# Shared experts computed in the dense expert stage, and VectorE's side work in attention cut into short pieces

## What was changed

The computation of the shared experts leaves the attention block. For batches 6 and 7 it becomes the first two of now 66 dense steps: the shared weights stand in for an expert pair, and a factor 0.5 for the gates. For batches 0 to 5 it is laid between the dense steps, one batch to 12 steps, in the two PSUM banks of the sparse stage's transposes; the first gathered row of a tile waits until its batch has been added. There are six gather buffers in place of four, and the first tile is added from step 6 on, not 8. In attention, VectorE's side work, so far several operations behind one maximum, is cut at more units: one to three operations each. The router's normalisation statistics, top 8, mask, gates and slots come later by up to some ten units, and ScalarE's exponential for the router moves from unit 13 of the first step to unit 1 of the second.

```diff
-                            if isinstance(b, int) and b == B - 1:
-                                shared_up(0)
-                                shared_up(1)
...
-            def shared_up(b):
-                if b >= 2:
...
             run(pe, step, first)
-
-            pe.wait_ge(z2c_ready, 2 * B)
-            for b in range(2, B):
-                shared_down(b - 2)
-                shared_up(b)
-            shared_down(B - 2)
-            shared_down(B - 1)
...
                             act.activation(Z2[:, b], z2c[:], ACT.Copy).then_inc(z2c_ready, 1)
-                        if (g, u) == (0, 13):
+                        if (g, u) == (1, 1):
                             act.wait_ge(shifted_ready, b + 1)
                             act.activation(prob[:], prob[:], ACT.Exp).then_inc(prob_exp, 1)
...
             run(act, step, first)
-            act.wait_ge(pv_done, 4 * QT * B)
-            for b in range(B):
-                act.wait_ge(sh_mm, b + 1)
-                if b >= 2:
-                    act.wait_ge(sh_hid, b - 1)
-                act.activation(act_g[:, b % 2, :], (ps_m, ps_e)[b % 2][0][:], ACT.Silu).then_inc(sh_gated, 1)
...
                 else:
-                    pool.wait_ge(rows_out, b + 1).then_inc(pool_passed, 1)
+                    pool.wait_ge(r_chain, r_count(b, 8)).then_inc(pool_passed, 1)
                     pool.tensor_tensor(picks[:, b, :, 1, :], gate[:], Mv[:], ALU.mult).then_inc(picks_kept, 1)
...
-                    if u == 3 and has(t, g, "Mprev"):
-                        split_rows(mn)
-                    if u == 10 and has(t, g, "Xprev"):
-                        if pg == 0 and not (isinstance(t, int) and pb == 0):
+                    if u in (3, 4) and has(t, g, "Mprev"):
+                        split_rows(mn, u - 3)
+                    if u in (10, 11, 12) and has(t, g, "Xprev"):
+                        if u == 10 and pg == 0 and not (isinstance(t, int) and pb == 0):
                             dve.wait_ge(t_turned, pb)
-                        output(pn, pg)
+                        output(pn, pg, u - 10)
                     b = t + 1
                     if has(t, g, "F"):
-                        if (g, u) == (0, 5):
-                            stats(b)
+                        if g == 0 and u in (5, 6, 7):
+                            stats(b, u - 5)
...
+                        if (g, u) == (3, 15):
                             dve.wait_ge(h2_ready, b + 1)
-                            for q in range(QT):
+                            for q in (0, 1):
+                                dve.bn_stats(tstats[:, q, :], h2c[:, q, :])
+                    b = t - 2
+                    if has(t, g, "R"):
+                        if (g, u) == (0, 0):
+                            for q in (2, 3):
                                 last = dve.bn_stats(tstats[:, q, :], h2c[:, q, :])
                             last.then_inc(t_chain, 1)
+                        if (g, u) == (0, 1):
                             dve.wait_ge(t_chain, 3 * b + 3).then_inc(dve_passed, 1)
                             for q in range(QT):
                                 last = dve.bn_aggr(tmv[:, q, :], tstats[:, q, :])
                             last.then_inc(t_var, 1)
...
-                        if (g, u) == (0, 11):
+                        if (g, u) == (0, 12):
                             dve.wait_ge(logit_done, b + 1)
                             dve.tensor_tensor(logit[:, :, 0:E], psC[:, 0:QT * E].rearrange("p (q e) -> p q e", q=QT),
                                               rbias[:].unsqueeze(1).to_broadcast([P, QT, E]), ALU.add
                                               ).then_inc(r_chain, 1)
+                        if (g, u) == (0, 13):
                             dve.wait_ge(r_chain, r_count(b, 1)).then_inc(dve_passed, 1)
-                            for q in range(QT):
+                            for q in (0, 1):
+                                dve.max(top[:, q, :], logit[:, q, 0:E])
+                        if (g, u) == (0, 14):
+                            for q in (2, 3):
                                 last = dve.max(top[:, q, :], logit[:, q, 0:E])
                             last.then_inc(r_chain, 1)
-                        if (g, u) == (0, 12):
+                        if (g, u) == (0, 15):
                             dve.wait_ge(r_chain, r_count(b, 2)).then_inc(dve_passed, 1)
-                            first = top[:, :, 0:1]
-                            dve.tensor_tensor(prob[:, :, E:E + 8], top[:], first.to_broadcast([P, QT, 8]), ALU.subtract)
-                            dve.tensor_tensor(prob[:, :, 0:E], logit[:, :, 0:E], first.to_broadcast([P, QT, E]),
+                            greatest = top[:, :, 0:1]
+                            dve.tensor_tensor(prob[:, :, E:E + 8], top[:], greatest.to_broadcast([P, QT, 8]),
+                                              ALU.subtract)
+                            dve.tensor_tensor(prob[:, :, 0:E], logit[:, :, 0:E], greatest.to_broadcast([P, QT, E]),
                                               ALU.subtract).then_inc(shifted_ready, 1)
+                        if (g, u) == (1, 0):
                             dve.wait_ge(shifted_ready, b + 1).then_inc(dve_passed, 1)
                             dve.memset(top[:, :, TOPK:8], UNPICKED).then_inc(r_chain, 1)
-                        if (g, u) == (0, 13):
                             dve.wait_ge(r_chain, r_count(b, 3)).then_inc(dve_passed, 1)
-                            for q in range(QT):
+                            for q in (0, 1):
+                                dve.match_replace(repl[:, q, :], top[:, q, :], logit[:, q, :], TAKEN)
+                        if (g, u) == (1, 1):
+                            for q in (2, 3):
                                 last = dve.match_replace(repl[:, q, :], top[:, q, :], logit[:, q, :], TAKEN)
                             last.then_inc(r_chain, 1)
-                        if (g, u) == (0, 14):
+                        if (g, u) == (1, 2):
                             dve.wait_ge(r_chain, r_count(b, 4))
                             dve.wait_ge(macc_ready, b + 1)
                             dve.tensor_tensor(M[:], repl[:, :, 0:E], logit[:, :, 0:E], ALU.not_equal
                                               ).then_inc(mask_ready, 1)
-                        if (g, u) == (1, 0):
+                        rank = psC[:, 0:QT * E].rearrange("p (q e) -> p q e", q=QT)
+                        if (g, u) == (1, 5):
+                            dve.wait_ge(rank_done, b + 1)
+                            if not (isinstance(b, int) and b == 0):
+                                dve.wait_ge(picks_kept, b)
+                            kept = dve.scalar_tensor_tensor(out=Mv[:], in0=rank, scalar=float(CAP), in1=M[:],
+                                                            op0=ALU.is_lt, op1=ALU.mult)
+                            if not routed_to_slots(b):
+                                kept.then_inc(rows_out, 1)
+                        if (g, u) == (1, 6) and routed_to_slots(b):
+                            dve.tensor_tensor(slot1[:], rank, base1[:].unsqueeze(1).to_broadcast([P, QT, E]),
+                                              ALU.add).then_inc(rows_out, 1)
+                        if (g, u) == (1, 7):
                             dve.wait_ge(prob_exp, b + 1)
                             dve.tensor_reduce(lsum[:], prob[:, :, 0:E], AX.X, ALU.add)
                             dve.tensor_reduce(gsum[:], prob[:, :, E:E + TOPK], AX.X, ALU.add).then_inc(r_chain, 1)
-                        if (g, u) == (1, 1):
+                        if (g, u) == (1, 8):
...
-                        if (g, u) == (1, 2):
+                        if (g, u) == (1, 9):
...
-                            dve.wait_ge(r_chain, r_count(b, 8))
-                        if (g, u) == (1, 6):
-                            dve.wait_ge(rank_done, b + 1)
-                            rank = psC[:, 0:QT * E].rearrange("p (q e) -> p q e", q=QT)
-
-                            kept = dve.scalar_tensor_tensor(out=Mv[:], in0=rank, scalar=float(CAP), in1=M[:],
-                                                            op0=ALU.is_lt, op1=ALU.mult)
-                            if not routed_to_slots(b):
-                                kept.then_inc(rows_out, 1)
-                                continue
-                            dve.tensor_tensor(slot1[:], rank, base1[:].unsqueeze(1).to_broadcast([P, QT, E]),
-                                              ALU.add).then_inc(rows_out, 1)
+                        if (g, u) == (1, 13) and routed_to_slots(b):
                             dve.wait_ge(rows_out, b + 1)
                             dve.tensor_tensor(slot1[:], slot1[:], Mv[:], ALU.mult).then_inc(r_chain, 1)
+                        if (g, u) == (1, 14) and routed_to_slots(b):
                             dve.wait_ge(r_chain, r_count(b, 9)).then_inc(dve_passed, 1)
```

(166 more changed lines are left out.)

38 lines of the change are left out of this document (10 added, 28 removed).

## The program it belongs to

```python
h = tower(x)                                   # 8 layers of two convolutions, 8 batches x 512 tokens x 128
h = h + attention(layernorm(h))                # differential attention, 8 heads, two softmax maps each, group norm
def ffn(x):                                    # x = layernorm(h)
    router_logits = einsum('bsd,ed->bse', x, router_w) + bias          # 64 experts, top 6
    hg = einsum('bsd,efd->bsef', x, shared_w_gate)                     # 2 shared experts, hidden size 64
    hu = einsum('bsd,efd->bsef', x, shared_w_up)
    shared_out = einsum('bsef,edf->bsd', silu(hg) * hu, shared_w_down) / 2
    ...                                        # top 6 of softmax, capacity 768 rows per expert
    hg = einsum('ecd,efd->ecf', expert_in, w_gate)
    hu = einsum('ecd,efd->ecf', expert_in, w_up)
    expert_out = einsum('ecf,edf->ecd', silu(hg) * hu, w_down)
    sparse = segment_sum(gate * expert_out, token)
    return shared_out + sparse
h = h + ffn(layernorm(h))
```

## The kernel as it stood

| | |
|---|---|
| median of 3 runs | 1491.19 us (1481.49 to 1491.69) |
| profiled execution | 1489.85 us, span 1488.0 us |
| busy in the span | PE 1323.7 us (89%), DVE 1010.5 (68%), ACT 694.5 (47%), POOL 534.5 (36%) |
| attention, 477 to 1010 us of the span | PE 470.84 us busy, DVE 437.79, ACT 357.07, POOL 291.09 |
| end of attention and router, 1010 to 1059.5 us | PE 32.37 us, DVE 19.23, ACT 22.21, POOL 12.73 |
| rest of the attention block, 1059.5 to 1078.5 us | PE 17.75 us, DVE 9.37, ACT 3.58, POOL 0 |
| sparse experts, 1078.5 to 1285.75 us | PE 201.89 us, DVE 130.50, ACT 88.44, POOL 0 |
| dense stage and gathers, 1285.75 to 1488 us | PE 166.36 us, DVE 131.51, ACT 39.40, POOL 141.01 |

### Profiler output for the unedited kernel

One profiled execution on the slowest core, in us unless ns is written; L12 is line 12 of the kernel. 1 busy time (PEld: TensorE's weight loads), 2 busy tenths in 40 slices (PEclk: granted clock), 3 DMA queues, 4 the chain that ended last, 5 costly groups with the idle time before them and its releaser, 6 DMA issues. The chain is left out here.

```text
span 1488.0 us, 26486 instructions
## 1 busy us (share of the span) xinstructions
PE 1323.7 (89%) x8640; PEld 818.3 (55%) x8640; DVE 1010.5 (68%) x2231; ACT 694.5 (47%) x1330; POOL 534.5 (36%) x607
## 2 busy tenths in 40 slices
PE   6999999999974799889898989796799999999990
PEld 5999999999971223333333333232456555544440
DVE  6566666666652688978788888783457775577773
ACT  3433443344332467767676767565244444322220
POOL 2221121112103312476767676453100000277775
PEclk9999999999995799999999999899899999999995
DMA  7950000000006345271725444300088888667887
GB/s 220 405 232 1 0 0 0 0 0 0 0 3 117 69 71 106 45 143 36 137 68 94 85 75 99 50 10 5 0 290 284 284 284 284 216 197 197 197 169 66
DMA packets 99821, 168.82 MB, mean 113 GB/s; under 512 B 20143, under 2 KB 61494, under 8 KB 96534
## 3 DMA queue, kind: packets, MB, share of 16 engines
q1 hardware_dynamic: 90518, 152.18, 36.7%
q0 software_dynamic: 9216, 15.58, 6.8%
HBM read 95.97 MB, written 74.97 MB: 115 GB/s over the span
## 5 line engine op out<-in xcount | busy, mean ns | idle before, releaser
L1232 DVE TENSOR_REDUCE nm<-ps_m 128x1 f32<-128x512 f32 x512 | 328.4, 681 | 81.9 <-PE ps_m L757 79.6
L966 ACT ACTIVATE ex<-ps_e 128x512 f32<-128x512 f32 x512 | 288.3, 597 | 121.0 <-PE ps_e L772 118.7
L757 PE MATMUL ps_m<-stack 96*128 96x512 bf16 x512 | 201.8, 399 | 48.1 <-DVE nm L1232 28.7
L1777 POOL DMA_INDIRECT got<-expert_out,idx x144 | 141.0, 979 | 275.9 <-DMA expert_out<-yt 232.3
L772 PE MATMUL ps_e<-stack 98*128 98x512 bf16 x512 | 197.6, 388 | 13.4 <-ACT ex L966 10.8
L209 PE MATMUL y<-conv_w,X 128*128 (+1 forms) x1536 | 183.2, 277 | 0.0
L209 PE MATMUL y<-conv_w,hidden 128*128 (+1 forms) x1536 | 182.0, 276 | 0.0
L209 PEld LDWEIGHTS y<-conv_w,X 128*128 128x128 f32 x1536 | 178.0, 194 | 0.0
L209 PEld LDWEIGHTS y<-conv_w,hidden 128*128 128x128 f32 x1536 | 176.6, 192 | 0.0
L161 POOL TENSOR_TENSOR X<-X,gb 128x512 f32<-128x512 f32 x64 | 66.4, 1038 | 306.0 <-PE y L209 306.0
L1099 POOL DMA_INDIRECT dispatched<-R,sidx x144 | 142.1, 986 | 60.8 <-issue 50.7
(11 more groups left out here) (206 smaller groups left out, 1963.8 us busy)
## 6 DMA issues: line engine op xcount, KB each, us to landing
dispatched<-zrow SPq DMA_DIRECT2D x48, 512.0 KB, 5.5
stack<-parts_scratch SPq DMA_DIRECT2D x192, 128.0 KB, 7.7
rows<-dispatched SPq DMA_DIRECT2D x32, 768.0 KB, 5.2
expert_out<-yt SPq DMA_DIRECT2D x32, 768.0 KB, 3.8
gates_spread<-dense_gates SPq DMA_DIRECT2D x128, 128.0 KB, 3.5
parts_scratch<-parts SPq DMA_DIRECT2D x32, 384.0 KB, 2.8
wgu<-in_experts_gu SPq DMA_DIRECT2D x64, 128.0 KB, 2.0
wdn<-in_experts_down SPq DMA_DIRECT2D x64, 64.0 KB, 1.9
```

The lines of the kernel that those rows point to most:

```text
L757: pe.matmul(ps_m[M_BANK[u]][:], stack[par][2 * mp_][0:KT, h, q * P:(q + 1) * P], stack[par][2 * mp_ + 1][0:KT, h, :], start=True, stop=Tru ...
L966: act.activation(ex[:, 4 * (c % 2) + u % 4, :], ps_e[u % 2][:], ACT.Exp, scale=float(HD) ** -0.5).then_inc(exp_done, 1)
L1232: dve.tensor_reduce(nm[:, g % 2, u:u + 1], ps_m[M_BANK[u]][:], AX.X, ALU.max, negate=True).then_inc(max_ready, 1)
L1777: pool.indirect_dma_start(got[m % NG][:, k, :], None, dram["rows_y"], bass.IndirectOffsetOnAxis(ap=idx[:, m, k:k + 1], axis=0)).then_inc(g ...
```

## Expected

Attention was taken as bound by VectorE and TensorE waiting for each other, the dense stage by TensorE, with the kernel ending behind GpSimd's gathers. 1491 - 19 + 2 + 3 - 12 = 1465 us, range 1452 to 1481.

## Measured

The kernel now needs 0.81% less time.

| | before | after |
|---|---|---|
| median | 1489.76 us (9 runs) | 1478.58 us (1473.73 to 1482.76, 9 runs) |
| ratio after/before | | 0.9919 (95%: 0.9901 to 0.9937) |
| profiled execution | 1489.85 us, span 1488.0 | 1482.02 us, span 1480.2 |

One execution of before took 2663.12 us; the ratio leaves it out. The kernel is faster by 0.8%, 11.2 us between the medians and 12 us by the ratio. Between the two profiled executions it is 7.8 us, since the one of after lies 3.4 us above its median.

What follows compares the result with a forecast made beforehand.

Steps and rivals of the forecast that it cites:

- 19 us from the removed shared stretch: End of attention: without the eight shared batches after GpSimd's last pick, the expert stage begins about 19 us sooner.
- 2 back for a lower clock: Start of the expert stage: TensorE will have idled before it, so a lower clock costs 2 us.
- 3 back in the dense stage: Dense stage: gathers hide most of 21 us of shared work; first rows may wait for gather and shared additions, costing 3 us.
- 12 from the cut side work: Attention: shorter side work on VectorE cuts its and TensorE's waits for each other, 1.5 us per batch, 12 in all.
- The strongest other way: Attention: in-order TensorE waits for late mask, rank matmul and normalised rows, 3 us per batch, 24 lost, ending at 1501 us.

## Afterwards

### Why the prediction was wrong

I had forecast 1465 us (1452 to 1481) from 1491, with four terms: 19 us from the removed shared stretch, 2 back for a lower clock, 3 back in the dense stage, and 12 from the cut side work. The measured time is 1478.58 us. It lies inside the range, near its upper end, but of the 26 us forecast only 11 to 12 came.

- **The main cause: the term of 12 us for the cut side work came out as nothing that can be measured, since a chain on GpSimd paces the batches.** With the shared experts moved and the side work left whole the kernel took 1479.73 us, ratio 0.9918; the whole change has 0.9919. The step that failed was from the waits between VectorE and TensorE to time: I took a shorter wait of these two for a shorter batch. The batches keep to a chain on GpSimd. It runs from the statistics of the stream after attention (h2c), which VectorE makes, over the normalised rows, masks and the last five of the previous batch's 24 row scatters to a remainder of the next batch's first projection, for which ScalarE waits. This chain took 22.0 us and the way back to its start 47.3, together one batch, and at both ends the receiver waited: GpSimd 3.07 us for the statistics, ScalarE 4.16 us for the remainder. Once VectorE was quicker, ScalarE reached its place behind that chain 4.16 us early, where it had been 1.24; its exponentials stood, and behind them TensorE and VectorE. The second step of a batch took 21.6 us instead of 16.4, and that ate the 4.1 us which the three others gained. I had written of VectorE's and TensorE's waits alone, and left out ScalarE's wait for GpSimd, although it was in the profile before. What shows that it is the chain and the place of the scatters in it: with all the work kept and two of the five scatters issued earlier, in GpSimd's wait ahead of the chain, the kernel took 1466.17 us, 12 us less than the changed one. ScalarE's wait fell to 1.44 us and the second steps of batches 3, 4 and 6 to 17.1 or 17.2, some of it by the clock, which stayed at full speed in them.
- **What the cut side work is worth without that chain: more than I had said.** In batch 2, which has no scatters ahead of the remainder and no stretch of lower clock, the batch took 63.9 us instead of 66.6, 2.7 us less, where I had put 1.5. With the last five scatters of each sparse batch left out the cut brought 16.4 us (spans of single executions, 1464.1 and 1447.7). Not all of that is VectorE's: the uncut kernel has four stretches of half clock in batches 3 to 6, the cut one none. At 1.6 us each (a first step of 18.1 us with one, 16.5 without) this would be about 6 of the 16 us, by my estimate.
- **The change also moved the chain's start.** The statistics of h2c, cut in pieces, arrive three units later, and those for the next batch's norm two. The chain itself became 2.2 us shorter by it (24.2 to 22.0), as GpSimd no longer waits for the second ones, but the way back became 3.3 us longer (43.9 to 47.3), in part by the clock (a stretch of half clock now falls in it). With both sets of statistics put back whole and all other side work cut the kernel took 1472.84 us, 6 under the changed one, with intervals that overlap, and batches 3 to 6 took 66.8 to 68.9 us, where they had taken 68.1 to 68.2 before. So where the chain starts as before, the cut brings little too: the loop was at the pace of the other engines already. With those of h2c alone it took 1482.08: GpSimd then waited for the others.
- **19 us from the removed stretch: right as the length of the stretch, too much as a gain.** The stretch was 19.0 us long, 1059.46 to 1078.50. From it went 2.6 us of hand-over: the expert stage begins 2.86 us after GpSimd's last pick, where it was 0.27 us behind VectorE's last addition. GpSimd's DRAIN at the end of the block takes 3.2 us in both kernels; the shared stage had hidden it. With the last five scatters left out it took 0.73 us and the hand-over 0.40; why is open.
- **2 us for the clock and 3 for the dense stage: right in sum, each off by 0.7 to 0.9.** TensorE's granted clock stood at half of full speed when the expert stage began, the level of 1.2 GHz, and its first four weighted matmuls took 1.55 us where they had taken 0.98. The stretch to the first dense matmul grew by 1.3 us (206.9 to 208.2), and that from there to the end by 3.9 (202.3 to 206.3): 5.2 us, where I had charged 5. The gathers hid the 21 us of shared work as forecast, apart from those 3.9.
- **The strongest other way, TensorE waiting for the late mask and rank at 3 us per batch, did not happen.** In batch 2, with mask and rank as late as anywhere but no scatters ahead of the remainder, the second step took 16.0 us (16.2 before). With the last scatters left out and mask and rank where they were it took 15.9 to 16.1 in batches 2 to 6.

The move's gain by these figures: 19.0 - 2.6 - 5.2 = 11.2 us, beside 10 us between the medians of before and of the move alone (1489.6 and 1479.73). The profiled executions of before and after differ by less, 7.8 us, as attention's last pick ended 3.4 us later in the one of after (1062.90 and 1059.46).

The Trainium skill, page "DMA: Bandwidth & Descriptors", section "Latency and other measured facts", gives about 1 us for the first byte of a DMA issued from GpSimd and puts it down to GpSimd's own work on it. The trace fits that: each indirect scatter holds GpSimd for 0.97 us and the next follows after another 0.30. When the first byte moved was not read from it. So five scatters are 6.4 us of GpSimd's own time, and the wait for the last of them to land is 1.50 us more.

### What to carry to other kernels

When an engine that looks like the limit is made quicker, look first at what the others in the loop already wait for, the short waits too: an engine that waits 1.24 us once per batch for a third one arrives ahead of it already, and what it gains is added to that wait. Follow the loop once around: where the receiver waits at each of its hand-overs (1.87 and 1.24 us here), only a shorter loop makes the batch shorter. In such a loop the place of an operation counts beside its length: the statistics that start another engine's chain should come early and together, and work for which nobody else waits (scatters) belongs into that engine's idle times ahead of the chain, not inside it. When a stage is taken from the end of a block, ask what it had hidden: the end of another engine's work (2.6 us here), and a clock kept high.

### What the runs showed that I had not expected

- GpSimd once stood still ahead of a scatter for 8.9 us, with no release that the profile shows, before the change and after it, each time ahead of the 18th scatter of the fifth sparse batch, the 114th of the kernel. Timeline of GpSimd after:

```profile
947.03 0.97 POOL L1064 DMA_INDIRECT dispatched<-R,sidx  x1 [8.94 <-issue]
948.31 0.97 POOL L1064 DMA_INDIRECT dispatched<-R,sidx  x1 [0.30 <-issue]
949.31 0.25 POOL L997 TENSOR_SCALAR tve<-tmv 128x4 f32<-128x4 f32 x1
...
951.00 3.13 POOL L1113 TENSOR_SCALAR R<-h2c,tmv,trstd 128x128 f32<-128x128 f32 x4 [0.22 <-POOL trstd L999]
```

  R is late by it, and VectorE waits 5.00 us for scores (3.1 before): the first step of batch 7 takes 24.3 us, and 21.7 before. All six kernels that issue 24 scatters per batch have it there, 7.6 to 10.6 us long. The two that issue 19 have it as well, but later and shorter: 2.99 us, again ahead of the 114th scatter, which is their last, at 978.6 and 997.4 us. Without the last five scatters of a batch and with the side work cut, the first step of batch 7 takes 16.6 us, 7.7 less than in the changed kernel: the larger part of that kernel's gain which I had not forecast. So the pause goes with the count of scatters and not with the time or the batch. What it is was not tried.
- TensorE's granted clock fell to half of full speed for stretches of 3.4 us, about once per batch, and where it fell moved with the change. In the kernels with the side work uncut such a stretch came about 1 us into the first step of each of batches 3 to 6, behind a wait of TensorE for a maximum (1.76 us in batch 4). In the changed kernel those steps had none; the stretch came in the second step instead, in batch 4 from 759.01 on, right behind TensorE's wait of 3.85 us for the exponentials, and in batch 5 it was twice as long. With both sets of statistics back the second steps took 17.7 and 18.0 us without such a stretch, 19.5 and 19.6 with one: 1.5 to 1.9 us of the changed kernel's loss in the second step are then its clock, by estimate. In the window 670 to 940 us the kernel with cut side work and without the last scatters has a granted clock of 1.00, the uncut one without them 0.98. How much of the 16.4 us between these two is clock was not tried by itself; batch 2, where no such stretch fell in either, shows 2.7 us per batch without it.
